# Normalising the attention output inside the last head, and one loop for projection, layer norm and gates

## The chip, the core and the metric

The kernel runs on one core of a Trainium2 chip. Its engines are TensorE (PE, matmuls and transposes into PSUM; its weight loads are a row of their own, PEld), VectorE (DVE), ScalarE (ACT), GpSimd (POOL) and SyncE (SP), which here only issues DMAs; ACT and POOL issue some too. Each engine runs its own instructions in order and waits on semaphores. The metric is the time of one execution on the device, in microseconds (us). The median of three timed runs of the kernel before is 2230.9 (2229.8 to 2233.19).

## What is computed

A block of a vision transformer with a mixture of experts, in float32. x is 48 x 48 tokens of 384 channels (2304 tokens), 12 heads of 32 channels, 8 experts of which each token takes 2:

```python
h = _ln_c(x)                                          # layer norm over channels
q, k, v = split_heads(h @ qkv_w + qkv_b)              # 12 heads x 2304 x 32
attn = (q * scale) @ k.T + rel_h + rel_w              # biases from q and two tables
out = softmax(attn) @ v
x = x + out @ proj_w + proj_b
t = _ln_t(x)
gates = softmax(t @ Wg + bg); topk_g, topk_i = top_k(gates, 2)
y_e = gelu(t @ W1[e] + b1[e]) @ W2[e] + b2[e]         # for the chosen experts
x = x + sum_e combine[:, e] * y_e
```

The softmax is split: attention sums unnormalised exponentials times v, with a column of ones in v that gives the row sums, and the division by these sums comes later. A float32 product is made of three fast ones: each operand is split into a rounded part (`_hi`) and the remainder (`_lo`), and hi x hi, hi x lo and lo x hi are summed.

## The kernel before

The phases are blocks of code one behind the other: q, k, v and the tables (`phase_qkv`, `phase_rel`), `phase_attention`, `phase_proj`, `phase_gates`, `phase_experts`. Between two phases all engines wait for each other.

**Attention** (from line 644) goes through 12 heads of 54 units each. A unit is one tile of 128 keys against a block of 768 queries (18 tiles x 3 blocks, `QB` = 768). For unit k of a head PE makes the scores of the unit three ahead (four matmuls, lines 860 and 863), ACT takes exp twice (`p_hi` rounded, `p_f` full, lines 930 and 936), the remainder `p_lo = p_f - p_hi` is made on DVE for two units out of three and on POOL for the third (line 722), and PE multiplies both parts by v (four matmuls, line 873). Beside this, PE makes the scores of the next head once more in another order for the row maxima (line 849) and DVE reduces them (line 974); in the last head this ends with unit 11. The maxima of a block are turned by PE, written to DRAM by SP and read back as a row of the query tile (`load_max`). At the end of each block ACT and DVE copy the result out of PSUM (`o_t`, lines 945 and 983), POOL joins its two halves (lines 821 and 823), and SP stores result and row sums to DRAM (`store`, lines 755 and 756: `o_d`, `sums_d`).

SP's order in the loop over heads is written out by hand: `rest(h)` loads the remaining keys and v of head h+1 and, as blocks of head h end, its query tiles (`load_query_rest`, lines 638 to 640), writes maxima and stores results; then `start(h+1)` waits for the first scores of head h+1, loads keys and queries of head h+2 (`load_hi`) and does `load_max(h+1, 2)`, whose maxima are turned in unit 14; only then comes `store(h, 2)`. SP waits in order: everything behind such a wait is later. After the last `rest` the kernel before loads the results of ten heads into SBUF (line 798), then stores the three blocks of head 11.

**Projection** (`phase_proj`, line 1028): all row sums are loaded as 128 x 216, inverted (line 1185), written to DRAM and read back as 12 rows. Then six blocks of 384 tokens: PE spreads the 12 rows over 384 channels by matmuls with a 0/1 matrix (line 1120), DVE multiplies (line 1164), ACT rounds (1158), DVE makes the remainder (1166), PE multiplies by the weights (27 matmuls, line 1132), DVE adds x + bias (line 1173; the bias was added by POOL, line 1112) and takes statistics (1180). x comes in three loads from SP. ACT and DVE split the projection's weights here (1153, 1187).

**Gates** (`phase_gates`, line 1201): one square root and reciprocal for all tokens (lines 1301, 1341), then six blocks: DVE normalises (1352), SP stores, PE transposes (1265), ACT rounds (1307), DVE makes the remainder (1360), PE multiplies by the gate weights (nine matmuls of 8 columns, line 1278), ACT adds the bias (1311). At the end 18 small transposes, softmax over eight gates, and the rank of each gate (lines 1380 to 1394), which the experts wait for.

## Time and profile before

| | |
|---|---|
| median of the timed runs | 2230.9 us |
| profiled execution, its own time | 2227.99 us |
| its span, first to last instruction | 2226.2 us |
| mean granted clock of PE | 0.945 |
| PE busy | 2092.3 us, 94% |
| DVE busy | 1773.6 us, 80% |
| ACT busy | 1650.6 us, 74% |
| POOL busy | 755.4 us, 34% |

Busy times are of one profiled execution, and all later times are microseconds from the start of its span. A row of the timeline gives start, duration, engine, line, operation, output and inputs, and how many instructions were merged; in square brackets stands how long the engine was idle before it and what released it. A granted clock of 1.00 is 2.4 GHz and 0.50 is 1.2 GHz. Matmuls are pipelined, so that the duration of one is longer than the distance to the next.

### The profile page before, as it was taken

How to read it: one execution, taken by the hardware profiler on the slowest of the kernel's cores; microseconds unless marked ns; L12 is line 12 of the kernel's file. 1: busy time of each engine (PE TensorE's matmuls, PEld its weight loads, DVE VectorE, ACT ScalarE, POOL GpSimd, SP SyncE). 2: the span in 40 equal slices, each digit the busy share in tenths (PEclk: the TensorE clock that was granted, in tenths of full speed). 3: DMA queues.
4: the chain of work that ended last, by engine and by line, in shares of the span. 5: the costliest groups of instructions: out<-in, count | busy, mean ns of one | idle time of the engine just before them, and what ended most of it. 6: DMA issues, size and time to landing. Idle time of an engine off the chain costs nothing. (4 is left out here: it accounts for less than half of the span.)

```text
span 2226.2 us, 38086 instructions
## 1 busy us (share of the span) xinstructions
PE 2092.3 (94%) x12644; PEld 1936.4 (87%) x12644; DVE 1773.6 (80%) x3334; ACT 1650.6 (74%) x2908; POOL 755.4 (34%) x519
## 2 busy tenths in 40 slices
PE   6977899999999999999999999675999999999997
PEld 6977788888888888888888888463999999999997
DVE  5667899998999999999999996476777777777774
ACT  3354488888888888888888889412787777778785
POOL 0060045544444454454445545511121221111211
PEclk9955599999999999999999999786999999999999
DMA  6889876554655556365545632323666767666774
GB/s 212 240 246 301 249 136 107 106 102 74 133 88 109 90 106 117 74 117 102 107 83 101 131 75 70 98 106 108 198 219 216 222 220 221 216 217 215 215 219 108
DMA packets 121594, 338.20 MB, mean 152 GB/s; under 512 B 17984, under 2 KB 57496, under 8 KB 114740
## 3 DMA queue, kind: packets, MB, share of 16 engines
q1 hardware_dynamic: 109152, 308.88, 53.9%
q0 software_dynamic: 10400, 19.87, 4.1%
q10 hardware_dynamic: 1920, 7.88, 1.3%
q8 instruction: 69, 1.13, 0.2%
q14 instruction: 53, 0.43, 0.1%
HBM read 269.62 MB, written 66.97 MB: 151 GB/s over the span
## 5 line engine op out<-in xcount | busy, mean ns | idle before, releaser
L974 DVE TENSOR_REDUCE mx<-ps_m 128x1 f32<-128x384 f32 x1212 | 642.1, 552 | 100.8 <-PE ps_m L849 95.4
L722 POOL TENSOR_TENSOR p_lo<-p_f,p_hi 128x768 fp32r<-128x768 f32 x216 | 401.1, 1857 | 680.7 <-ACT p_f L936 680.7
L930 ACT ACTIVATE p_hi<-ps_s 128x768 fp32r<-128x768 f32 x648 | 528.4, 815 | 139.2 <-PE ps_s L863 135.9
L936 ACT ACTIVATE p_f<-ps_s 128x768 f32<-128x768 f32 x648 | 525.1, 810 | 1.3 <-POOL p_lo L722 1.3
L722 DVE TENSOR_TENSOR p_lo<-p_f,p_hi 128x768 fp32r<-128x768 f32 x432 | 418.9, 970 | 31.7 <-ACT p_f L936 30.8
L849 PE MATMUL ps_m<-all_keys,query_hi 128*128 128x384 f32 x1212 | 409.1, 342 | 7.6 <-DVE mx L974 7.6
L1644 ACT CAST w_hi<-w_raw 128x384 fp32r<-128x384 f32 x600 | 290.3, 516 | 134.2 <-PE ps_o L1621 128.3
L1762 DVE TENSOR_TENSOR w_lo<-w_raw,w_hi 128x384 fp32r<-128x384 f32 x600 | 316.5, 555 | 76.9 <-ACT w_hi L1644 76.7
L860 PE MATMUL ps_s<-query_hi,all_keys 128*128 128x384 f32 x1296 | 336.0, 340 | 5.0 <-SPq L783 4.1
L873 PE MATMUL ps_o<-p_hi,val 128*65 128x384 f32 x1296 | 330.8, 336 | 1.9 <-POOL p_lo L722 1.7
L863 PE MATMUL ps_s<-query_rest,all_keys 121*128 121x384 f32 x1296 | 331.8, 337 | 0.0
L873 PE MATMUL ps_o<-p_lo,val 128*65 128x384 f32 x1296 | 331.7, 337 | 0.0
L849 PEld LDWEIGHTS ps_m<-all_keys,query_hi 128*128 128x128 f32 x1212 | 226.9, 188 | 45.4 <-DVE mx L974 21.4
L1580 POOL DMA_INDIRECT out<-y,to_i x50 | 80.2, 1604 | 522.6 <-ACT y L1676 361.3
L860 PEld LDWEIGHTS ps_s<-query_hi,all_keys 128*128 128x128 f32 x1296 | 231.7, 188 | 15.2 <-SPq L782 4.5
L863 PEld LDWEIGHTS ps_s<-query_rest,all_keys 121*128 121x128 f32 x1296 | 236.9, 189 | 0.0
L873 PEld LDWEIGHTS ps_o<-p_lo,val 128*65 128x65 f32 x1296 | 175.3, 135 | 50.2
L1621 PE MATMUL ps_o<-w_hi,h_hi 128*128 128x384 f32 x600 | 206.7, 344 | 0.0
L1621 PE MATMUL ps_o<-w_hi,h_lo 128*128 128x384 f32 x600 | 202.8, 338 | 0.0
L1621 PE MATMUL ps_o<-w_lo,h_hi 128*128 128x384 f32 x600 | 202.6, 338 | 0.0
L873 PEld LDWEIGHTS ps_o<-p_hi,val 128*65 128x65 f32 x1296 | 176.0, 136 | 29.4 <-POOL p_lo L722 4.2
L1798 DVE TENSOR_TENSOR h_lo<-h_f,h_hi 128x256 fp32r<-128x256 f32 x300 | 127.6, 425 | 42.8 <-ACT h_f L1670 37.5
(199 smaller groups left out, 2999.0 us busy)
## 6 DMA issues: line engine op xcount, KB each, us to landing
w_raw<-w_u SPq DMA_DIRECT2D x200, 576.0 KB, 4.8
query_rest<-rel_lo_d SPq DMA_DIRECT2D x36, 864.0 KB
query_rest<-q_hi_d SPq DMA_DIRECT2D x36, 576.0 KB
query_rest<-q_lo_d SPq DMA_DIRECT2D x36, 576.0 KB
rel_hi_d<-room SPq DMA_DIRECT2D x6, 2016.0 KB, 13.7
rel_lo_d<-out_lo SPq DMA_DIRECT2D x6, 2016.0 KB, 18.6
query_hi<-rel_hi_d SPq DMA_DIRECT2D x24, 432.0 KB, 18.8
v_d<-v_sb SPq DMA_DIRECT2D x6, 1170.0 KB, 8.0
```

The source lines that it names most:

```text
L722: engine.tensor_tensor(p_lo[r][:], p_f[idx % 2], p_hi[r][:].bitcast(F32), ALU.subtract).then_inc(lo_done(0, idx)[0], 1)
L849: pe.matmul(ps[:, c, 0:TB], query_hi[tp][:, tile], key_hi[tp][:, keys], start=True, stop=True).then_inc(mm_ok, 1)
L860: pe.matmul(ps_s[:, bank + c, 0:TB], key_hi[par][:, j * P:(j + 1) * P], query_hi[par][:, b * QB + c * TB:b * QB + (c + 1) * TB], start=Tru ...
L863: last = pe.matmul(ps_s[:, bank + c, 0:TB], key_rest[par][:, j * P:(j + 1) * P], query_rest[b][0:TOP, j // 3, c * TB:(c + 1) * TB], start= ...
L873: last = pe.matmul(ps_o[0:VW, c, 0:TB], val[par][:, j, :], part[r][:, c, :], start=(j == 0 and part is p_hi), stop=(j == TILES - 1 and par ...
L930: act.activation(p_hi[r][:], ps_s[:, bank:bank + 2, 0:TB], ACT.Exp).then_inc(hi_ok, 1)
L936: act.activation(p_f[idx % 2], ps_s[:, bank:bank + 2, 0:TB], ACT.Exp).then_inc(f_ok, 1)
L974: dve.tensor_reduce(mx[s // TILES][:, s // 3 % 6, col:col + 1], ps_m[:, c, 0:TB], AX.X, ALU.max).then_inc(mx_ok, 1)
L1621: mm = pe.matmul(ps_o[:, t, 0:C], v[w][:, f, cut], wt[w][:, f, :], start=(q + f + m == 0), stop=(q == QUARTERS - 1 and f == FC - 1 and m = ...
L1644: act.copy(hi[par][:, j % KC, :], raw[par][:, j % KC, :]).then_inc(whi_ok, 1)
L1762: low = dve.tensor_tensor(lo[par][:, k, :], raw[par][:, k, :], hi[par][:, k, :].bitcast(F32), ALU.subtract)
L1798: dve.tensor_tensor(h_lo[w][:, f, :], h_f[:, f, :], h_hi[w][:, f, :].bitcast(F32), ALU.subtract).then_inc(g_lo, 1)
```

## The change

- In head 10, SP loads the row sums of heads 0 to 9 (as 128 x 180) and their results behind `start(10)` and `store(9, 2)`, then the projection's weights; DVE inverts the sums behind unit 14 of head 10 (`FLAT_AT`), and SP writes the reciprocals to DRAM (`rec_d`).
- When the scores of head 10 are done, SP reads each of the ten rows of reciprocals back to 32 partitions (`load_spread`), into the tiles of keys and queries that head 10 no longer needs. Then come the store of head 10's last block, its sums (inverted on DVE in unit 13 of head 11), `load_max(11, 2)` and its spread. Blocks 0 and 1 of head 11 are stored, loaded back, inverted (units 29 and 47) and spread in the same way.
- In head 11 DVE copies the weights in rounded form (unit 8) and, from unit 14 to 31, one instruction per unit: for each of two groups of 128 channels and three blocks of 768 tokens a multiplication by the reciprocals, a rounding copy and a remainder. The third group's first block follows in units 36 and 37.
- POOL's joining of the last block of head 11, its store, its reciprocals and their way through DRAM move into the next phase.
- `phase_proj` and `phase_gates` become `phase_middle`: one loop over six blocks with product, x + bias, statistics, root, normalisation (now on ACT), transposes and logits. The matmuls that spread the reciprocals are gone. x comes in six loads, on ACT's queue, between `p_b` and the gate weights. The logits take six matmuls instead of nine (both parts of the gate weights side by side in 16 columns); the small transposes are made in each block; the table for Exp is loaded ahead by an extra instruction.

The diff, cut to its core (`HEADS` = 12, `QBLOCKS` = 3, `KC` = 3, `S` = 2304, `TB` = 384, `TPB` = 3):

```diff
+LAST = HEADS - 1
+FLAT_HEADS = HEADS - 2
+FLAT_AT = 14
+WEIGHTS_AT = 8
+TENTH_AT = 13
+PIECES_AT = 14
+OWN_AT = (29, 47)
+THIRD_AT = 36
+def load_own(sp, b, room, own, o_d, sums_d, ok):
+    cols = slice(b * QB, (b + 1) * QB)
+    sp.dma_start(own[:, b * R11:(b + 1) * R11],
+                 sums_d[LAST:LAST + 1, cols].rearrange("a (p n) -> (a p) n", p=HD)).then_inc(ok, 16)
+    sp.dma_start(room[LAST * HD - 2 * P:P, 2, cols], o_d[LAST * HD:C, cols]).then_inc(ok, 16)
+def load_spread(sp, h, cols, o_hi, rec_d, ok):
+    rows = slice(h * HD % P, h * HD % P + HD)
+    sp.dma_start(o_hi[h * HD // P][rows, cols].bitcast(F32), rec_d[h:h + 1, cols].broadcast_to([HD, cols.stop - cols.start])).then_inc(ok, 16)
 # phase_attention, sync
-            for h in range(HEADS - 1):
+            for h in range(FLAT_HEADS):
                 rest(h, h % 2)
             for g in range(2):
-                sp.wait_ge(ot_out[g], 32 + 32 * QBLOCKS * OALL_HEADS // 2)
+                sp.wait_ge(ot_out[g], 32 + 32 * 15)
+            sp.dma_start(rflat, sums_d[0:FLAT_HEADS, :].rearrange("h n -> (h n)").rearrange("(p n) -> p n", p=P)).then_inc(sums_in, 16)
             for c in range(KC):
...
+            sp.dma_start(w_raw, proj_w.rearrange("(k p) n -> p k n", p=P)).then_inc(w_in, 16)
+            sp.wait_ge(r_ok, 1)
+            sp.dma_start(rec_d[0:FLAT_HEADS, :].rearrange("h n -> (h n)").rearrange("(p n) -> p n", p=P), rflat).then_inc(rec_out, 16)
+            rest(FLAT_HEADS, 0, last=True)
+            sp.wait_ge(rec_out, 16)
+            sp.wait_ge(s_ok, UNITS * LAST)
+            for h in range(FLAT_HEADS):
+                load_spread(sp, h, slice(0, S), o_hi, rec_d, spread_in)
+            store(FLAT_HEADS, 0, 2)
+            sp.wait_ge(ot_out[0], 32 + 32 * 17)
+            sp.wait_ge(ot_out[1], 32 + 32 * 16)
+            sp.dma_start(tenth, sums_d[FLAT_HEADS:LAST, :].rearrange("a (p n) -> (a p) n", p=HD)).then_inc(sums_in, 16)
+            sp.dma_start(room[64:96, 2, :], o_d[FLAT_HEADS * HD:LAST * HD, :]).then_inc(all_in, 16)
+            sp.wait_ge(r_ok, 2)
+            sp.dma_start(rec_d[FLAT_HEADS:LAST, :].rearrange("a (p n) -> (a p) n", p=HD), tenth).then_inc(rec_out, 16)
+            load_max(LAST, 2)
+            sp.wait_ge(rec_out, 32)
+            load_spread(sp, FLAT_HEADS, slice(0, S), o_hi, rec_d, spread_in)
+            for b in range(2):
+                store(LAST, 1, b)
...
+                load_own(sp, b, room, own, o_d, sums_d, own_in)
+                sp.wait_ge(r_ok, 3 + b)
+                store_own(sp, b, own, rec_d, rec_out)
...
 # phase_attention, vector
+            def divided(k):
+                if k == WEIGHTS_AT:
+                    dve.wait_ge(w_in, 16)
+                    dve.wait_ge(pv_ok, UNITS * LAST + RING)
+                    dve.tensor_copy(w_hi, w_raw)
+                if k == TENTH_AT:
+                    dve.wait_ge(sums_in, 32)
+                    dve.reciprocal(tenth, tenth).then_inc(r_ok, 1)
...
+                n, phase = divmod(k - PIECES_AT, 3)
...
+                if phase == 0:
+                    dve.wait_ge(all_in, 16 * (KC if c < 2 else KC + 1))
+                    dve.wait_ge(spread_in, 16 * (FLAT_HEADS if c < 2 else HEADS))
+                    dve.tensor_tensor(room[:, c, cols], room[:, c, cols], o_hi[c][:, cols].bitcast(F32), ALU.mult).then_inc(of_ok, 1)
+                elif phase == 1:
+                    dve.wait_ge(of_ok, n + 1)
+                    dve.tensor_copy(o_hi[c][:, cols], room[:, c, cols]).then_inc(oh_ok, 1)
+                else:
...
+                    dve.tensor_tensor(o_lo[c][:, cols], room[:, c, cols], o_hi[c][:, cols].bitcast(F32), ALU.subtract).then_inc(ol_ok, 1)
...
+                    if h == FLAT_HEADS and k == FLAT_AT:
+                        dve.wait_ge(sums_in, 16)
+                        dve.reciprocal(rflat, rflat).then_inc(r_ok, 1)
+                    if last:
+                        divided(k)
 # phase_middle, tensor
+            for i in range(BLOCKS + 2):
+                if i < BLOCKS:
+                    product(i)
+                if i >= 2:
+                    logits(i - 2)
+                if 1 <= i <= BLOCKS:
+                    transposed(i - 1)
+                if i >= 2:
+                    by_token(i - 2)
 # phase_middle, scalar
+            act.dma_start(p_b[:], proj_b.rearrange("(a n) -> a n", a=1).broadcast_to([P, C])).then_inc(pb_in, 16)
+            for g in range(X_LOADS):
+                rows = slice(g * TILES // X_LOADS, (g + 1) * TILES // X_LOADS)
+                act.dma_start(x1[:, rows, :], x.rearrange("(t p) c -> p t c", p=P)[:, rows, :]).then_inc(x_in[g], 16)
+            act.dma_start(g_raw[:], gate_w.rearrange("(k p) n -> p k n", p=P)).then_inc(g_in, 16)
...
+            act.wait_ge(g_in, 16)
+            act.copy(g_both[:, :, 0:EXPERTS], g_raw[:]).then_inc(gw_hi_ok, 1)
+            act.wait_ge(gb_in, 16)
+            for i in range(BLOCKS + 2):
+                if i >= 2:
+                    logits_out(i - 2)
+                if i < BLOCKS:
+                    rooted(i)
+                if i == 0:
+                    rounded(1)
+                if i == BLOCKS:
+                    act.activation(warm[:], root[:, 0:1], ACT.Exp)
+                if 1 <= i <= BLOCKS:
+                    turned_hi(i - 1)
+                if i < BLOCKS:
+                    normalised(i)
+                if i == 2:
+                    rounded(2)
 # phase_middle, vector
+            dve.tensor_tensor(w_lo[:], w_raw, w_hi.bitcast(F32), ALU.subtract).then_inc(w_lo_ok, 1)
+            left(0)
+            for i in range(BLOCKS):
+                added(i, 0)
+                added(i, 1)
+                measured(i, 0)
+                added(i, 2)
+                measured(i, 1)
+                step(measured(i, 2))
+                normalised(i)
+                if i == 0:
+                    scaled(1)
...
+                    left(1)
+                if i:
+                    turned_lo(i - 1)
...
+                if i == 2:
+                    scaled(2)
+                    left(2)
+            turned_lo(BLOCKS - 1)
```

In `phase_middle`, `scaled`, `rounded` and `left` are the multiplication, rounding and remainder of a block of 768 tokens of the last channel group; `normalised` on DVE is the statistics chain of three tiles, on ACT the normalisation itself.

## Rows read from the trace of the kernel before

**Rows 1.** Windows: us; busy PE, PEld, DVE, ACT, POOL; clock; DMA share; GB/s.

```profile
1353.90:1414.60 60.70, 58.43 (x316) 46.00 (x314) 32.41 (x28) 55.85 (x80) 35.21 (x22) 1.00 0.17 55
...
1415.20:1521.80 106.60, 69.55 (x324) 52.48 (x324) 63.36 (x121) 21.45 (x24) 22.19 (x13) 0.76 0.34 117
```

**Rows 2.** Timeline at both ends of the middle stretch.

```profile
1414.65 0.55 DVE L983 COPY o_t<-ps_o 65x384 f32<-65x384 f32 x1 [3.31 <-PE ps_o L873]
...
1515.01 0.31 DVE L1380 TENSOR_REDUCE top<-ps_g 128x18 f32<-128x144 f32 x1 [4.01 <-PE ps_g L1292]
...
1519.41 2.09 DVE L1394 TENSOR_REDUCE rank<-beats 128x144 f32<-128x1152 f32 x1
...
1521.99 0.20 POOL L1543 MEMSET raw_ones<- 128x128 f32 x1 [69.08 <-POOLq L1203]
```

**Rows 3.** Windows with DMA at work.

```profile
1338.00:1342.00 4.00, 3.59 (x21) 2.95 (x20) 3.68 (x6) 3.13 (x5) 2.05 (x4) 1.00 0.73 92
...
1434.00:1436.00 2.00, 1.92 (x3) 0.46 (x2) 0.00 (x0) 0.00 (x0) 0.95 (x1) 0.50 1.07 404
```

**Rows 4.** DMA issues in the middle: size, median us from issue to landing.

```profile
rflat<-sums_d SPq DMA_DIRECT2D x1, 108.0 KB, 2.8
```

**Rows 5.** Groups by line in the middle: busy, mean ns, idle before.

```profile
L1173 DVE TENSOR_TENSOR x<-ps_y,x 128x384 f32 (+1 forms) x18 | 9.3, 550 | 2.5 <-PE ps_y L1132 2.5
...
L1180 DVE BATCH_NORM_STATS2 x_stats<-x (+1 forms) x18 | 8.9, 549 | 1.2 <-DVE x L1173 1.2
...
L1360 DVE TENSOR_TENSOR xt_lo<-ps_t,xt_hi 128x1152 f32 (+1 forms) x6 | 8.1, 1354 | 5.7 <-ACT xt_hi L1307 5.7
...
L1185 DVE RECIPROCAL rflat<-rflat 128x216 f32<-128x216 f32 x1 | 1.5, 1503 | 8.3 <-DMA rflat<-sums_d 8.3
...
L1336 DVE BATCH_NORM_AGGREGATE mv<-x_stats 128x2 f32<-128x6 f32 x18 | 1.3, 151 | 1.9 <-PEq L1034 1.9
...
L1301 ACT ACT_TABLE_LOAD x1 | 1.3, 1283 | 11.9 <-issue 11.9
```

**Rows 6.** Timeline of head 11, DVE and POOL.

```profile
1338.94 1.81 DVE L722 TENSOR_TENSOR p_lo<-p_f,p_hi 128x768 fp32r<-128x768 f32 x1
...
1355.94 0.96 DVE L722 TENSOR_TENSOR p_lo<-p_f,p_hi 128x768 fp32r<-128x768 f32 x1 [0.45 <-ACT p_f L936]
...
1372.13 1.85 POOL L722 TENSOR_TENSOR p_lo<-p_f,p_hi 128x768 fp32r<-128x768 f32 x1
...
1372.99 2.83 DVE L722 TENSOR_TENSOR p_lo<-p_f,p_hi 128x768 fp32r<-128x768 f32 x2 [1.70 <-ACT p_f L936]
```

**Rows 7.** Timeline of the projection loop, weight loads of three matmuls.

```profile
1481.10 0.54 PEld L1132 LDWEIGHTS ps_y<-pw_lo,o_hi 128*128 128x128 f32 x3
```

**Rows 8.** Chain of work, first and third group of expert matmuls.

```profile
1552.80 5.17 PE ps_h L1608 x27
...
1561.46 3.24 PE ps_h L1608 x27
```

**Rows 9.** Timeline of head 10, units 14 to 16.

```profile
1261.06 1.01 DVE L974 TENSOR_REDUCE mx<-ps_m 128x1 f32<-128x384 f32 x2
...
1262.85 0.34 PE L849 MATMUL ps_m<-all_keys,query_hi 128*128 128x384 f32 x1
...
1262.89 0.28 SPq L756 DMA_DIRECT2D sums_d<-o_t  x1
```

**Rows 10.** SP's waits: total us, times, longest.

```profile
SPq L803 <- DMA sums_d<-o_t: 1.2, 1, 1.2
```

**Rows 11.** Timeline of SP in head 10, last load before the spreads' place.

```profile
1328.76 0.36 SPq L640 DMA_DIRECT2D query_rest<-rel_lo_d  x1
```

**Rows 12.** DMA issues 1231 to 1236, behind the row loads.

```profile
all_keys<-k_hi_d SPq DMA_DIRECT2D x1, 288.0 KB, 15.0
```

**Rows 13.** DMA issues 1263 to 1267, alone and the next.

```profile
all_keys<-k_lo_d SPq DMA_DIRECT2D x1, 288.0 KB, 3.6
...
all_keys<-k_hi_d SPq DMA_DIRECT2D x1, 288.0 KB, 4.7
```

More of the change, by code:

```diff
@@ L777, in rest @@
                         store(h, par, b)
-                start(h + 1, 1 - par, h == HEADS - 2)
-                store(h, par, 2)
+                if not last:
+                    start(h + 1, 1 - par)
+                    store(h, par, 2)
             sp.sem_inc(hi_in[0], HI_LOADS)
@@ L834, in head @@
                         for c in range(2):
-                            if idx == TILES * (b + 1) + (1 + c) * POOL_EVERY - 1:
+                            if idx == TILES * (b + 1) + (1 + c) * POOL_EVERY - 1 and not (last and b == QBLOCKS - 1):
                                 joined(h, par, b, c)
@@ new lines, in normalised, with turned_hi @@
+            def normalised(i):
+                act.wait_ge(shift_ok, i + 1)
+                if i >= 2:
+                    act.wait_ge(xn_out[i % 2], 16 * (i // 2))
+                for t in range(TPB):
+                    tile = TPB * i + t
+                    last = act.activation(xn[i % 2][:, t, :], x1[:, tile, :], ACT.Identity, bias=shift[:, tile:tile + 1],
+                                          scale=rstd[:, tile:tile + 1])
+                last.then_inc(xn_ok, 1)
+            def turned_hi(i):
+                act.wait_ge(t_ok, i + 1)
+                if i >= 2:
+                    act.wait_ge(l_ok, i - 1)
+                act.copy(xt_hi[i % 2][:], ps_t[:, :, 0:TB]).then_inc(thi_ok, 1)
```

516 lines of the change are left out of this document (239 added, 277 removed).

## The prediction

> **What bounds the kernel now.** I read the stages first [rows 1]. In the later part of head 11 PE is busy 58.4 of 60.7 us at a granted clock of 1.00 (2.4 GHz): attention is bound by PE. Between the last head and the experts it is busy 69.6 of 106.6 us, of which much is at the lower level (1.2 GHz; the mean granted clock is 0.76), and no other engine is busier: that stretch is a row of dependent steps. Then the timeline of its two ends [rows 2]: the last output copy starts at 1414.65 and takes 0.55, so it ends at 1415.20; the rank ends at 1519.41 + 2.09 = 1521.50. The stretch to be shortened is **106.3 us**; the experts behind it stay as they are, and so does the phase change (0.49, 1521.50 to 1521.99).
>
> **What the new middle costs.** The change takes the block end's stores, the load of the sums, the reciprocal, its trip through DRAM and the spreading matmuls off this stretch, and joins two loops into one. What is left, counted from its start M:
> - ACT issues p_b, six x loads and then g_raw on one queue, and waits for g_raw before its first Sqrt. The square root, so DVE's statistics chain, so the first xnn, so `transposed(0)`, which stands in PE's order ahead of `product(2)`, wait for 3.75 MB. At 404 GB/s [rows 3] that is 9.3; with about 2.8 for issue and landing (a load of 108 KB takes 2.8 [rows 4]) it is 12.1. Bias, a small copy, the table load of 1.28 [rows 5] and the Sqrt: root ready at M+14.3.
> - Six DVE steps of 0.15 to 0.27 (1.2; the shortest kind is 0.15 [rows 5]), `scaled(1)` and `left(1)` at 0.95 each (the two-source pass over 768 columns [rows 6]), between them ACT's rounding, two thirds of a 1.35 pass [rows 5]: DVE goes on at M+18.4. ACT normalises three tiles (1.8, an estimate: the 1152 columns of a 1.35 pass in three instructions) beside `left(1)`; nine transposes at the low clock, 2.0: PE starts `product(2)` at M+21.2.
> - From there PE sets the pace. A product is 27 matmuls, three of which are paced by 0.54 of weight loads [rows 7]: 4.8. Two-part logits (6 instead of 9 matmuls, 1.05), nine transposes (1.1, a third of a matmul's columns each; 1.6 at the pace of the weight loads) and three small ones (0.2) make 2.35 more, a block 7.15. DVE needs 3 x 0.55 + 3 x 0.55 + aggregate, root and chain 2.0 + remainder 1.35 [rows 5] = 6.65: just below PE. Products 2 to 5 are four times 4.8 and three times 2.35, and 1.9 for the low clock at the start: after an idle stretch the granted clock was 0.50 [rows 3], and 27 expert matmuls took 5.17 when PE began, 3.24 later [rows 8]. M+49.5.
> - Behind the last product: DVE's last add, two statistics, aggregate, root, chain and the remainder of block 4, 5.0, and 1.2 as the adds before them come late too; logits and transposes 2.3; Exp's table, now loaded early but ahead of the last turn, 0.9 seen; rounding 1.1, remainder 1.35, logits on a sparse PE 1.3, bias 0.6, turn 0.3, sum of the two halves 0.5: 14.5. From the first maximum to the rank 1515.01 to 1521.50 [rows 2], 6.5. End at M+70.5.
>
> With the phase change and 1.0 for some ten hand-overs, 72.0. **Gain 34.3**. Bounds: 8 less if g_raw lands with the first x and blocks go at DVE's 6.65; 8 more if a block takes 8.5, with one late hand-over in each. So 26 to 42.
>
> **What attention pays.** Three things enter a stretch that is bound by PE, so none of it can give time back.
>
> First, **the wait in head 10**. DVE waits for the sums of ten heads behind unit 14 (FLAT_AT). SP loads them only after `load_max(10, 2)` and `store(9, 1, 2)`, and the trace shows these stores: the second is issued at 1262.89 + 0.28 [rows 9], such a store lands 1.2 after its issue ends [rows 10], the load takes 2.8 [rows 4]: 1267.2. DVE is done with unit 14 about 1261.6 (the second half of two reductions at 1261.06 [rows 9]). Behind its wait stand the row maxima, and PE cannot run the second next one, at 1262.85 [rows 9], without them; p_lo too is held. The reciprocal of 180 columns is 1.50 x 180/216 = 1.25 [rows 5], the reduction 0.5: PE resumes at 1269.0 in place of 1262.85, 6.2 lost, with 1.9 for the clock [rows 8] **8.1**. Bounds 5.6 (both ends early by one hand-over, clock kept) to 9. The stores, 3.6 MB of loads and `load_rest_keys` behind it on SP are then late by as much; they are needed 50 us later.
>
> Second, **the wait at unit 13 of head 11**. DVE waits for the sums of head 10. Their store is issued behind ten spreads of 288 KB, which are issued from 1329.1 on (behind the row loads that end at 1328.76 + 0.36 [rows 11]). That queue is busy to about 1340.9 already (share 0.73 of 1338 to 1342 [rows 3]). The same queue serves in order: a 288 KB load lands after 15.0 behind the row loads [rows 12], after 3.6 alone, and the next of its kind 1.45 later (4.7 + 0.35 - 3.6) [rows 13]. Ten at 1.45 to 1.6 take 14.5 to 16: 1356.5; the store 1.5, the load 2.8: 1360.8. DVE is there before 1355.94, where unit 14's p_lo starts [rows 6]. Less one unit of lead (1.4) and with 0.6 for the reciprocal: **4**. Bounds: 0 if spreads go at 404 GB/s (7.3, not 15), 12 if one DRAM row read 32 times goes at half.
>
> Third, **DVE's eighteen pieces in units 14 to 31**. POOL and DVE don't overlap on two-source passes: p_lo takes 0.96 alone, 1.81 when POOL is at its joining work, and two take 2.83 when they begin in POOL's p_lo of 1.85 [rows 6]. Three units are 60.7/42 x 3 = 4.3 [rows 1] (42 units from 12 to 53); two p_lo of DVE and one of POOL take 3.75 of it. A piece adds two two-source passes and a copy per three units: 1.9 + 0.55 more, 6.2 in all. Six times 1.9 is 11.4, the joining work of block 0 falls in two of these and adds 0.7 each, less a little overlap: **12**. The copy is the unknown: the trace has no DVE copy within SBUF; 0.95 as a two-source pass is its upper end, half of that its lower. Bounds of the whole: 2 if DVE and POOL overlapped (4.35 of DVE's work in 4.3), 16 if the copy is a full pass behind the lock too.
>
> A rule of the Trainium skill (SBUF — State Buffer, Who interferes with whom) speaks against this part: VectorE and GpSimd hold one port pair exclusively, and a copy of VectorE between SBUF tiles can enter a two-port mode that takes the pair as well. By that rule the copy is short but locked (6.2 a period); if it were full length and unlocked, 5.65, some 3 us less in all. The first half agrees with the 1.81 beside 0.96; the second no row shows.
>
> Small: the copy of the projection weights in unit 8, **0.8** (0.6 to 1.35) on a DVE that is full there, and the third part in units 36 and 37, **0.6**. The reciprocals for head 11 (24 columns) and its loads lie in slack: five units between the joining and the wait; were that cover gone, each would cost up to 5. The maxima of block 2 (`load_max(11, 2)`), moved behind the sums of head 10, are needed at unit 33, over 20 us later. POOL's last joining moves behind two blocks of x and ends at M+14; its DRAM trip ends at M+30, and the part that needs it, `product(4)`, comes later than M+35.
>
> **Sum.** -34.3 + 8.1 + 4 + 12 + 0.8 + 0.6 = **-8.8**. The profiled execution took 2227.99 (span 2226.2), 2.9 under the median of 2230.9; from the median, 2222.1.
>
> **Rivals.** (A) *Attention pays less*: spreads at the full rate and passes that overlap. For it: DMA engines reach 404 GB/s on other loads; against it: the 32-row loads at 1.45 each and the 1.81. Sum -34.3 + 8.1 + 0 + 4 + 1.4 = -20.8: 2210. The same side: g_raw comes early, 6 less: 2216. (B) *The loop is slower than its parts*: DVE and PE wait for each other in turn, block 8.5: +7 in all, about -2: 2229, no change. For it: PE's order has logits and transposes of older blocks between products; against: each is due two products earlier. (C) *Slower*: the spreads go at half the rate of plain loads. Place: DVE's queue at unit 13 of head 11, price 15 more; it turns the sign from 27 us for ten spreads on (16 are forecast) and gives +6: 2237. For it: they read one row of DRAM over and over; against: the row loads, which broadcast too, ran at the pace that I use.
>
> **How the numbers follow.** The forecast (gains of 4.5 to 14 us) has 0.45, A 0.2, B 0.18, C 0.17. A measurement of this kernel tells 0.2% (4.5 us) from no change. So faster 0.65, same 0.18, slower 0.17. Range 2208 to 2236: it leaves out the far ends of A and C.
>
> **What would show it.** Right: DVE idle 5 to 6 us behind unit 14 of head 10, released by the load of the sums, with a granted clock of 0.50 behind it; a second gap of DVE at unit 13 of head 11, released by a DMA; units 14 to 31 of head 11 at some 2 us; ACT's first Sqrt about 14 us into the middle; then blocks 7.1 apart. Wrong: no DVE gap in head 10, a spread of 0.7 us, or a middle over 80.

## The result and the profile after

The changed kernel takes 2223.4 us (median of six runs, 2220.5 to 2225.2), 0.9958 of the kernel before (95% interval 0.9945 to 0.9970): 0.42% faster, some 9.4 us of the 2233.2 that the kernel before took beside it (median of five). One execution of the kernel before, of 4103.8 us, is left out of that ratio. Its profiled execution took 2220.45 (span 2218.7), 7.5 us under the one before. The forecast was 2222.1.

The profile splits these 7.5 us. The marks are the starts of DVE's copies of the output o_t, one at the end of every block of every head, and the end of the rank.

Timeline of the changed kernel (start, duration, engine, line, operation, output and input, idle time before it): the last copies of heads 9, 10 and 11, the rank, and the first instruction of the experts.

```profile
1234.25 0.54 DVE L1087 COPY o_t<-ps_o 65x384 f32<-65x384 f32 x1
...
1337.75 0.54 DVE L1087 COPY o_t<-ps_o 65x384 f32<-65x384 f32 x1
...
1435.51 0.55 DVE L1087 COPY o_t<-ps_o 65x384 f32<-65x384 f32 x1 [3.29 <-PE ps_o L944]
...
1512.14 2.08 DVE L1476 TENSOR_REDUCE rank<-beats 128x144 f32<-128x1152 f32 x1
...
1514.74 0.20 POOL L1625 MEMSET raw_ones<- 128x128 f32 x1 [49.85 <-POOLq L1140]
```

| stage | before | after | difference | forecast |
|---|---|---|---|---|
| up to the end of head 9 (code not changed) | 1232.98 | 1234.25 | +1.3 | 0 |
| head 10 | 96.26 | 103.50 | +7.2 | +8.1 |
| head 11 | 85.41 | 97.76 | +12.4 | +17.4 |
| middle: end of the last copy to the end of the rank | 106.30 | 78.16 | -28.1 | -34.3 |
| from there to the end of the span | 704.7 | 704.5 | -0.2 | 0 |

The net comes out as forecast because two terms that were each too large by 5 to 6 us, one a cost and one a gain, cancel.

Where the 28.1 us of the middle come from can be read at PE's first matmul of the projection (`ps_y`), before and after:

```profile
1441.69 1.33 PE L1132 MATMUL ps_y<-pw_hi,o_hi 128*128 128x384 f32 x3
```

```profile
1436.44 0.62 PE L1273 MATMUL ps_y<-val,all_keys 128*128 128x384 f32 x2 [0.97 <-DVEq L1427]
```

It starts 26.5 us behind the end of the last copy before the change and 0.4 behind it after; from there to the end of the rank it is 79.8 and 77.8 us. So 26.1 of the 28.1 appear where the sums' trip, the reciprocal and the spreading stood, and only 2.0 in the loops themselves. This is a reading of two timelines: no run here joins the loops without moving the trip.

The windows that answer to [rows 1] (busy PE, PEld, DVE, ACT, POOL; clock; DMA share; GB/s) are blocks 1 and 2 of head 11 and the middle; a third lies behind DVE's wait in head 10:

```profile
1374.10:1435.50 61.40, 54.59 (x272) 38.78 (x272) 49.12 (x43) 49.52 (x68) 36.70 (x20) 1.00 0.03 9
1436.10:1514.50 78.40, 50.54 (x270) 43.92 (x270) 52.70 (x132) 26.82 (x43) 21.83 (x23) 0.81 0.42 144
1268.00:1270.00 2.00, 0.55 (x2) 0.46 (x3) 1.85 (x3) 0.00 (x0) 0.00 (x0) 0.50 0.88 364
```

In head 11 DVE is now busy 49.1 of 61.4 us (32.4 of 60.7 before) and PE less than before; in the middle PE does 270 instructions for 324, at a mean granted clock of 0.81 for 0.76.

**Head 10.** DVE's reductions, its wait for the sums, SP's load of them, PE's row maxima behind the wait (timeline).

```profile
1262.34 0.55 DVE L1045 TENSOR_REDUCE mx<-ps_m 128x1 f32<-128x384 f32 x1
1267.71 1.28 DVE L1101 RECIPROCAL room<-room 128x180 f32<-128x180 f32 x1 [4.81 <-DMA room<-sums_d]
...
1265.80 0.35 SPq L839 DMA_DIRECT2D room<-sums_d  x1
...
1269.45 0.69 PE L920 MATMUL ps_m<-all_keys,query_hi 128*128 128x384 f32 x1 [5.16 <-DVE mx L1045]
```

The wait is where the forecast put it [rows 9]; the load landed 1.9 us after its issue, not 2.8, and PE came back at a clock of 0.50 (third window above).

**Head 11.** The copy of the weights, the wait at unit 13, and one period of three units among the pieces (DVE first, POOL's low part beside it), in the timeline.

```profile
1356.51 2.04 DVE L1051 CAST val<-room 128x1152 fp32r<-128x1152 f32 x1
...
1367.52 0.59 DVE L1054 RECIPROCAL room<-room 32x72 f32<-32x72 f32 x1 [2.15 <-DMA room<-sums_d]
...
1391.36 0.95 DVE L766 TENSOR_TENSOR p_lo<-p_f,p_hi 128x768 fp32r<-128x768 f32 x1
1392.23 0.95 DVE L1078 TENSOR_TENSOR query_rest<-room,all_keys 128x768 fp32r<-128x768 f32 x1
1393.10 0.95 DVE L766 TENSOR_TENSOR p_lo<-p_f,p_hi 128x768 fp32r<-128x768 f32 x1
1393.97 2.59 DVE L1071 TENSOR_TENSOR room<-room,all_keys 128x768 f32<-128x768 f32 x1
1396.59 0.56 DVE L1074 CAST all_keys<-room 128x768 fp32r<-128x768 f32 x1
1397.06 0.95 DVE L766 TENSOR_TENSOR p_lo<-p_f,p_hi 128x768 fp32r<-128x768 f32 x1
...
1393.23 2.51 POOL L766 TENSOR_TENSOR p_lo<-p_f,p_hi 128x768 fp32r<-128x768 f32 x1 [3.20 <-ACT p_f L1007]
```

The period is 1397.06 - 1391.36 = 5.70 us. In the kernel before it was 4.22 where POOL had no joining work either (its low parts start at 1403.39, 1407.62 and 1411.84), and 4.5 on the mean of a block (27.1 us for 18 units). DVE has no gap in it now; the product that starts inside POOL's low part ends 0.8 us after it and takes 2.59, though it takes 0.95 alone.

**The middle.** ACT's cast of the gate weights and its first Sqrt; then DVE's chain, which begins beside POOL's bias additions; PE's second start; and the late store of normalised rows with ACT behind it (timeline).

```profile
1450.75 0.21 ACT L1359 CAST g_both<-g_raw 128x24 fp32r<-128x24 f32 x1 [14.76 <-DMA g_raw<-gate_w]
1450.98 1.28 ACT L1334 ACT_TABLE_LOAD   x1
1452.27 0.20 ACT L1334 ACTIVATE root<-veps 128x3 f32<-128x3 f32 x1
...
1453.97 0.92 DVE L1419 TENSOR_SCALAR nt<-nt 128x3 f32<-128x3 f32 x1
...
1456.71 1.82 DVE L1390 TENSOR_TENSOR room<-room,query_hi 128x768 f32<-128x768 f32 x1
...
1461.26 2.18 PE L1283 MATMUL ps_t<-ident,xnn 128*128 128x128 f32 x9 [11.47 <-ACT xnn L1342]
...
1467.86 0.30 SPq L672 DMA_DIRECT2D rec_d<-room  x1
...
1470.00 0.48 SPq L1235 DMA_DIRECT2D xn_d<-xnn  x1
...
1476.26 1.91 ACT L1342 ACTIVATE xnn<-x,shift,rstd 128x384 f32<-128x384 f32 x3 [3.91 <-DMA xn_d<-xnn]
```

POOL's last twelve additions run from 1451.93 to 1464.89. Small steps of 128 x 3 take 0.92 beside them and 0.17 afterwards (0.17 for the same L1419 at 1465.79).

### The profile page after: what moved, and what is told of

It reads as the page before. It is cut to its first block and busy times, and to the rows that moved or that the text cites. A ratio compares the mean times of both kernels' runs of the same rounds, so it can differ in the third digit from the quotient of the medians.

```text
span 2218.7 us, 37794 instructions
## 1 busy us (share of the span) xinstructions
PE 2080.8 (94%) x12590; PEld 1928.1 (87%) x12590; DVE 1793.0 (81%) x3371; ACT 1658.2 (75%) x2927; POOL 760.7 (34%) x529
## 5 line engine op out<-in xcount | busy, mean ns | idle before, releaser
L766 POOL TENSOR_TENSOR p_lo<-p_f,p_hi 128x768 fp32r<-128x768 f32 x216 | 410.2, 1899 | 695.5 <-ACT p_f L1007 695.4
L766 DVE TENSOR_TENSOR p_lo<-p_f,p_hi 128x768 fp32r<-128x768 f32 x432 | 420.9, 974 | 16.4 <-ACT p_f L1007 16.1
```

Of the source, the lines that this page charges most:

```text
L766: engine.tensor_tensor(p_lo[r][:], p_f[idx % 2], p_hi[r][:].bitcast(F32), ALU.subtract).then_inc(lo_done(0, idx)[0], 1)
```

## The experiments

All are edits of the changed kernel, but for e10_before_lows. Each is timed against the kernel before on its own chip. Up to the end of head 9 the code is the same in all of them, and this stretch alone scatters by 13 us between the profiled executions (1232.98 to 1245.83); so the table gives the stages too. Where an edit does not touch them, head 10 took 103.3 to 104.7 us, head 11 97.55 to 97.76, the middle 77.4 to 78.2.

| kernel | head 10 | head 11 | middle | median | ratio to before (95%) |
|---|---|---|---|---|---|
| after | 103.50 | 97.76 | 78.16 | 2223.4 | 0.9958 (0.9945 to 0.9970) |
| e1_flat | 99.39 | 97.55 | 77.90 | 2217.1 | 0.9935 (0.9921 to 0.9948) |
| e2_pieces | 103.30 | 95.86 | 77.99 | 2222.5 | 0.9963 (0.9949 to 0.9976) |
| e3_lows | 104.09 | 97.10 | 77.41 | 2223.0 | 0.9964 (0.9950 to 0.9977) |
| e4_own | 103.63 | 97.74 | 76.07 | 2219.7 | 0.9951 (0.9938 to 0.9965) |
| e5_gate | 104.47 | 97.56 | 78.23 | 2228.2 | 0.9971 (0.9960 to 0.9982) |
| e6_hold | 104.43 | 97.65 | 72.79 | 2224.9 | 0.9953 (0.9940 to 0.9967) |
| e7_paced | 104.64 | 85.51 | 77.68 | 2215.7 | 0.9915 (0.9902 to 0.9929) |
| e8_all | 98.69 | 84.94 | 70.87 | 2205.2 | 0.9869 (0.9852 to 0.9887) |
| e9_x3 | 104.72 | 97.55 | 79.66 | 2234.7 | 0.9985 (0.9971 to 0.9998) |
| e10_before_lows | 97.03 | 82.00 | 105.13 | 2234.5 | 0.9991 (0.9979 to 1.0003) |
| e11_all_x3 | 98.68 | 84.90 | 73.12 | 2209.4 | 0.9886 (0.9862 to 0.9910) |

### e1_flat: the wait in head 10

```diff
-FLAT_AT = 14
+FLAT_AT = 19
```

> The reciprocal of the first ten heads' sums moves from unit 14 to unit 19 of head 10 (FLAT_AT), and nothing else. Theory: in the changed kernel DVE stood idle 4.81 us there for a load that had landed by 1267.7, and the row of maxima behind it carried PE into a slow stretch; head 10 was 7.2 us longer than before. Five units are about 7 us of ACT's work, so the load is there first: DVE's gap is gone, head 10 is 7 us shorter, the time falls from 2223.4 to about 2216.5. Rival 1: the 1.9 MB that SP loads beside the units is what slows head 10, not the wait; then the time stays within 1.5 us of 2223.4. Rival 2: SP's wait for the reciprocal now holds the loads of head 11's low keys and of its first queries by about 3.5 us, and PE waits at the start of head 11 instead: the gain is 3.5 or less, about 2220.

Head 10 became 4.1 us shorter, not 7. DVE's timeline there:

```profile
1279.54 1.27 DVE L1101 RECIPROCAL room<-room 128x180 f32<-128x180 f32 x1
1280.72 0.49 DVE L1045 TENSOR_REDUCE mx<-ps_m 128x1 f32<-128x384 f32 x1
1281.14 2.40 DVE L766 TENSOR_TENSOR p_lo<-p_f,p_hi 128x768 fp32r<-128x768 f32 x1
```

The gap is gone, so the wait was real and cost 4.1. What stays (99.39 - 96.26 = 3.1) is not that wait. Of it 2.4 lie in the block with the reciprocal (34.51 against 32.10): the pass takes 1.27, and the p_lo behind it ran 1.45 longer than its 0.95, as it now began inside a low part of POOL (1280.89 to 1282.72). That these two make the 2.4 is argued from their lengths. The other 0.7 lie in the last block (32.83 against 32.11), and e10_before_lows, whose head 10 is that of the kernel before, shows as much there (32.86). Rival 1, by which nothing would be gained, is out; head 11 is unchanged, so rival 2, with its wait at the head's start, is out too.

### e2_pieces: one piece to every second unit

```diff
+STEP = 2
-THIRD_AT = 36
+THIRD_AT = 50
...
-                n, phase = divmod(k - PIECES_AT, 3)
-                if 0 <= n < 2 * QBLOCKS:
+                at, off = divmod(k - PIECES_AT, STEP)
+                n, phase = divmod(at, 3)
+                if off == 0 and 0 <= n < 2 * QBLOCKS:
```

> The eighteen pieces of the last head run one to every second unit (units 14 to 48) rather than one to every unit (14 to 31), and the third part at units 50 and 51. In the changed kernel units 20 to 31 took 5.71 us for three, against 4.3 for three where ACT sets the pace, and the pieces cost about 8.5 us. Theory (DVE is full: two lows of 0.95, three pieces of 0.82 on the mean, and 1.65 us in which an instruction of DVE waits for POOL's): with half the pieces per unit DVE has 1.90 + 1.23 + 1.65 = 4.8 us of work to 4.3, so 0.5 us are lost in each of twelve periods, 6 in all: 2.5 us faster, about 2221. Rival 1: once DVE has slack, the time in which it waits for POOL overlaps with ACT's work, and the pieces are hidden whole: 8 us faster, 2215. Rival 2: each piece costs its own time wherever it stands, since the lows behind it are late by it: no change, 2223.

Head 11 is 1.9 us shorter, near the theory (2.5) and too small for the timed runs to show: 1.1 of it in block 0, which holds one piece fewer, and 0.8 in blocks 1 and 2 together, which take 30.73 and 30.50 us in place of 34.63 and 27.35. The pieces are not hidden by thinning them out, so rival 1 is out: both blocks are still about 3.5 us over the kernel before. A piece costs somewhat less, 0.39 us (7.1 for eighteen in these two blocks) against 0.50 (7.5 for fifteen in block 1 of the changed kernel). That weakens rival 2, a fixed price for each piece, and does not exclude it.

### e3_lows: POOL out of the last head

```diff
+FROM = 15
...
+            if h == LAST and idx >= FROM:
+                return lo_dve, ...
...
-                    if idx < UNITS:
+                    if idx < UNITS and not (last and idx >= FROM):
                         low(pool, ...)
...
-... and idx % POOL_EVERY < POOL_EVERY - 1:
+... and (idx % POOL_EVERY < POOL_EVERY - 1 or last and idx >= FROM):
                         low(dve, ...)
```

> From unit 15 of the last head on DVE makes every low part, also the third that POOL made; the pieces stand as in the changed kernel. Theory: what makes the pieces dear is that an instruction of DVE beside POOL's low part is held for the rest of it (2.60 us for a product that takes 0.95 alone), 1.65 us in three units, while POOL takes 0.95 us of work off DVE. Without POOL, DVE has three lows of 0.95 and three pieces of 0.82, 5.3 us to three units, against 5.71 measured: 0.4 us in each of six periods, 2 to 2.5 us faster, about 2221. Rival: the long instructions are an accident of the records or come from something else, and POOL's share is a help: 0.95 us more for DVE in each of six periods, 5.7 us slower, about 2229. The Trainium skill, SBUF — State Buffer, Who interferes with whom, has VectorE and GpSimd share one pair of ports that one of them holds at a time; it goes with the theory.

The sum moved little (97.10, 0.7 less where 2 to 2.5 were expected), but both halves of the theory show in it. DVE's timeline, then POOL's:

```profile
1386.15 0.94 DVE L1074 TENSOR_TENSOR room<-room,all_keys 128x768 f32<-128x768 f32 x1
1387.02 0.94 DVE L769 TENSOR_TENSOR p_lo<-p_f,p_hi 128x768 fp32r<-128x768 f32 x1
1387.88 0.54 DVE L1077 CAST all_keys<-room 128x768 fp32r<-128x768 f32 x1
1388.35 0.94 DVE L769 TENSOR_TENSOR p_lo<-p_f,p_hi 128x768 fp32r<-128x768 f32 x1
1389.22 0.94 DVE L1081 TENSOR_TENSOR query_rest<-room,all_keys 128x768 fp32r<-128x768 f32 x1
1390.09 0.94 DVE L769 TENSOR_TENSOR p_lo<-p_f,p_hi 128x768 fp32r<-128x768 f32 x1
1390.96 0.94 DVE L1074 TENSOR_TENSOR room<-room,all_keys 128x768 f32<-128x768 f32 x1
...
1403.28 0.29 DVE L1062 RECIPROCAL room<-room 32x24 f32<-32x24 f32 x1 [7.43 <-DMA room<-o_d]
...
1378.46 17.74 POOL L895 COPY o_low<-o_t 32x384 f32<-32x384 f32 x1 [10.73 <-DVE p_lo L769]
```

With one low part more, DVE does the same three units in 1390.96 - 1386.15 = 4.81 us, not 5.70: every instruction at its length alone. But now POOL is shut out. Its copy, 0.49 us elsewhere, took 17.74 and ended only when DVE fell idle; the store that hangs on it came late, and DVE waited 7.43 us for the last head's own sums. So the cost of the pieces is for the most part the contention of the two engines, and it can fall on either of them. Why POOL came through none of the 21 boundaries between DVE's instructions here is not shown: in the changed kernel DVE had no gap either from 1385.65 to 1405.48, and POOL's low parts within it took 2.5 us each, only 0.7 over their usual 1.85.

### e4_own: what stands behind the trip through DRAM in the middle

```diff
                     left(1)
+                    dve.wait_ge(own_in, 32)
+                    cut = slice(2 * R11, 3 * R11)
+                    dve.reciprocal(rec_own[:, cut], rec_own[:, cut]).then_inc(r_ok, 1)
...
-                if i == 1:
-                    dve.wait_ge(own_in, 32)
-                    ...
```

> In the middle stretch the reciprocal of the last head's third block of sums moves on DVE from behind block 1's chain to the end of block 0's. In the changed kernel SP stood at its store from 1454.6 to 1467.9, with the stores of the first normalised rows behind it; the first of these was issued at 1470.0, and ACT's third normalisation waited for it 3.9 us (until 1476.3), DVE then 4.2 us behind ACT's rounding. Theory: SP is free at about 1461.5, the store of block 0's rows lands before 1472, ACT's wait goes, DVE's gap with it, and the time falls by about 4 us to 2219.5. Rival 1: the two stores of SP are paced by their own length (6.9 us to land, three of them close together), so that ACT still waits some 2 us: 2221.5. Rival 2: PE's matmuls of block 2 and 3 are late anyway, since PE runs at half clock until it has worked for some us, and the gain is under 1 us: 2223.

ACT's wait for the store is gone and DVE's gap of 4.24 us is down to 0.91, but the middle is 2.1 us shorter, not 4 (76.07). The expectation had no name for the limit that took over. PE, starts of products 3 and 4:

```profile
1473.39 0.62 PE L1273 MATMUL ps_y<-val,all_keys 128*128 128x384 f32 x2
...
1480.59 0.62 PE L1273 MATMUL ps_y<-val,all_keys 128*128 128x384 f32 x2
```

From here on a block is 7.20 us of PE without a gap. In the changed kernel PE had stood idle for only 2.5 us around ACT's wait (1.29, 0.63 and 0.61 in three places), since it still had product 3 in hand; the rest of the wait had been covered.

### e5_gate: the gate weights by another queue

```diff
-            act.dma_start(g_raw[:], ...)     # and g_b
...
             load_spread(sp, LAST, query_block(1), o_hi, rec_d, spread_in)
+            sp.dma_start(g_raw[:], ...)      # and g_b
```

> The two gate loads (weights of 12 KB, biases) go out on SP's queue at the start of the middle stretch rather than on ACT's behind 3.75 MB of x and the bias of the projection. In the changed kernel the gate weights landed at 1450.7, 14.4 us after the phase began; ACT's first Sqrt, ready to go at 1448.5, stood behind their cast and ran at 1452.3, with its table load behind the cast too. Theory: the weights are there within 5 us, the Sqrt runs at 1450.0 on the same scale, PE comes back 2.3 us sooner and the time falls by 2 us, from 2223.4 to about 2221.5. Rival 1: on the way the load shares the transfer engines with x in any case and comes late again (x was 8.3 us from issue to landing): no gain, 2223. Rival 2: DVE's small steps after the root take 0.92 us rather than 0.17 as long as POOL adds the bias (until 1464.9), and an earlier start leaves more of them in that stretch: gain 1 us or less, 2222.5.

No gain: 78.23. ACT's timeline shows where it went.

```profile
1456.77 1.28 ACT L1334 ACT_TABLE_LOAD   x1 [6.78 <-DVE veps L1414]
...
1473.42 1.91 ACT L1342 ACTIVATE xnn<-x,shift,rstd 128x384 f32<-128x384 f32 x3 [2.86 <-DVE shift L1421]
...
1482.91 1.90 ACT L1342 ACTIVATE xnn<-x,shift,rstd 128x384 f32<-128x384 f32 x3 [3.54 <-DMA xn_d<-xnn]
```

The weights are early, the table load now waits for block 0's sums, and PE comes back 3.1 us sooner (22.1 after the end of the last copy, 25.2 before). Then ACT waits 2.86 for DVE's chain of block 1, which now falls beside POOL's additions, and 3.54 for the late store. Rival 2 is half right. That the wait for the store, which e4_own takes away, eats the rest is argued from these rows; e8_all, below, bears it out.

### e6_hold: POOL's additions out of the way of DVE's chain

```diff
                 pool.wait_ge(x_in[b], 16)
+                if b == 2:
+                    pool.wait_ge(ol_ok, 2)
+                if b > 2:
+                    pool.wait_ge(shift_ok, b - 1)
```

> POOL's additions of the projection's bias to x wait: block 2's until DVE has done block 0's chain and the remainder behind it, those of blocks 3 to 5 until the chains of blocks 1 to 3. In the changed kernel POOL added without a break from 1442.9 to 1464.9, and DVE's stretch from the reciprocal at 1452.5 to block 1's sums at 1461.1 took 8.6 us: five steps of 0.92 that take 0.17 later on, a product of 1.82 (0.95 later), a split of 0.97, a remainder of 1.72 (0.96 later). Theory (these are held by POOL's additions): the stretch takes 3.5 us, ACT's first normalised rows and PE's second start come about 4 us sooner (PE came back at 1461.3), and the time falls by 3 to 4 us, to about 2220. Rival: the steps are slow because each is the first of its kind, or from x's transfers; they stay at 0.92, and the additions of blocks 2 to 5, later by up to 10 us, hold DVE's sums of block 2 as well: no gain or up to 3 us slower, 2223 to 2226. The Trainium skill, SBUF — State Buffer, Who interferes with whom, has the two engines take turns at one pair of ports, which goes with the theory.

The middle is 5.4 us shorter (72.79), a little more than expected. DVE's steps:

```profile
1462.18 0.17 DVE L1423 TENSOR_SCALAR nt<-nt 128x3 f32<-128x3 f32 x1
...
1462.66 0.95 DVE L1394 TENSOR_TENSOR room<-room,query_hi 128x768 f32<-128x768 f32 x1
...
1465.38 1.02 DVE L1407 TENSOR_TENSOR x<-ps_y,x 128x384 f32<-128x384 f32 x2
```

From the reciprocal at 1461.58 to block 1's sums at 1465.38 it is 3.8 us in place of 8.6, with POOL's work put off and nothing else changed. The rival is out. The timed ratio moved by less (0.9953), within what the unchanged stretch ahead scatters by; the stage carries the verdict.

### e7_paced: no low parts for POOL, and a gap for it among the pieces

```diff
 (as e3_lows)
-TENTH_AT = 13
-PIECES_AT = 14
-OWN_AT = (29, 47)
-THIRD_AT = 36
+TENTH_AT = 20
+PIECES_AT = (14, 15, 16, 17, 18) + tuple(range(24, 37))
+OWN_AT = (31, 49)
+THIRD_AT = 44
```

> As e3_lows (DVE makes every low part of the last head from unit 15), and the pieces leave POOL a gap: five at units 14 to 18, thirteen at 24 to 36, with the tenth's reciprocal at unit 20 rather than 13, the own blocks' at 31 and 49, the third part at 44 and 45. In e3_lows fifteen instructions of DVE without a break, each at its length alone (0.94, 0.54), kept pace with ACT (4.3 us for three units), but POOL's copy of 32 x 384 took 17.74 us there, and DVE then waited 7.43 us for the load that hangs on it. Theory: the pieces cost next to nothing once POOL makes no low part, and what was left was that one wait and the tenth's. The last head's units 17 to 53 take 26 to 27 us for eighteen, against 34.6 and 27.4; with the tenth's wait gone the last head is 10 to 11 us shorter than in the changed kernel: 2212.5. Rival 1: POOL's copy and sum are kept out by DVE's lows alone, land late again, and one of the waits for the own sums comes back with 3 to 7 us: 2217. Rival 2: the ten spreads, not the tenth, end the wait ahead of unit 14's piece, and 2 us stay: 2214.5.

(The three units that the expectation puts at 4.3 us took 4.81 in e3_lows, as above.) Head 11 is 12.3 us shorter, as long as before the change (85.51 and 85.41); the timed ratio falls from 0.9958 to 0.9915. POOL's copy took 1.57 us, not 17.74, and both waits of DVE for sums are gone:

```profile
1385.64 1.57 POOL L895 COPY o_low<-o_t 32x384 f32<-32x384 f32 x1 [9.38 <-DVE p_lo L769]
```

### e10_before_lows: POOL's share without any pieces

The edit is that of e3_lows, on the kernel before.

> The kernel before the change, with one edit: from unit 15 of the last head on DVE makes every low part, also POOL's third. There are no pieces here, so it prices POOL's share alone. In the kernel before, eighteen units of the last head's second and third block took 27.1 us each; in e3_lows the third block, with no pieces, took 25.71. Theory: POOL's low part of 1.85 us, behind which PE's product and one exponential wait, and which holds DVE beside it, is what makes the pace 27.1; with DVE alone (0.95 of 1.43 us a unit) both blocks take about 25.5 us, and the last head is 3 us shorter: 2228 to 2230.9 before. Rival: ACT's two exponentials set 27.1 and e3_lows's third block was short because work had been held up ahead of it: no change in the second block.

Head 11 takes 82.00 us, 3.4 less than before; the second and third block 25.83 and 25.31. The windows of blocks 1 and 2, which answer to the first row of [rows 1]:

```profile
1365.30:1416.40 51.10, 50.14 (x280) 40.99 (x278) 35.85 (x37) 48.75 (x71) 8.39 (x8) 1.00 0.20 63
```

PE does 280 instructions in 51.1 us, 5.48 a us, against 316 in 60.7, 5.21, at the same clock. (The timed ratio, 0.9991, is too wide to tell 3.4 us from nothing.) PE "busy 58.4 of 60.7" was no proof that PE was the bound. It also prices the pieces without POOL: 85.51 - 82.00 = 3.5 us for all that was added to head 11.

### e9_x3 and e11_all_x3: x in three loads

```diff
-        X_LOADS = BLOCKS
+        X_LOADS = BLOCKS // 2
...
-                pool.wait_ge(x_in[b], 16)
+                pool.wait_ge(x_in[b // 2], 16)
```

> One part of the change taken back: x comes in three loads of 1152 KB rather than six of 576 KB. In the changed kernel POOL's first addition waited 6.4 us for the first load, and block 0's chain then waited until 1450.7 for the gate weights, 2.2 us behind its own readiness (1448.5). x moved at some 380 GB/s, so half a megabyte more is 1.6 us more for the first load. Theory: block 0's sums are ready 1.6 us later, at 1450.1 on that scale, still ahead of the gate weights: the middle stretch stays at 78.2 within 0.7 us, time 2223.4. Rival: a larger load lands only as a whole and shares its engines with those behind it (8.3 us from issue to landing at 576 KB), the first addition comes 4 us later, and the middle takes 80 us: 2225.5.

> The same on e8_all, whose gate weights come early and whose first Sqrt waits for block 0's sums alone. Theory: without that cover the 1.6 us of the larger first load show in full; the middle stretch goes from 70.9 to 72.5 us. Rival 1: the first load comes 4 us later and the middle takes 75 us. Rival 2: PE, at half clock when it starts, makes up for it, or the rest of x (which comes no later) does: 71.

POOL's first addition, with the three loads and then with six (timelines of e9_x3 and of the changed kernel):

```profile
1457.42 2.91 POOL L1253 TENSOR_TENSOR x<-x,p_b 128x384 f32<-128x384 f32 x3 [8.40 <-DMA x<-x]
```

```profile
1442.86 2.95 POOL L1253 TENSOR_TENSOR x<-x,p_b 128x384 f32<-128x384 f32 x3 [6.42 <-DMA x<-x]
```

The wait is 2.0 us longer. In e9_x3 the first Sqrt came only 0.4 later behind the last copy's end, so the gate weights do hide the larger load there, as the theory says; still the middle is 1.5 us longer (79.66), which is the rival's 80 and not the theory's 78.2 within 0.7. A likely cause, not tested by itself, is that POOL's additions, now later, lie beside more of DVE's steps: the first product of block 0's chain (L1417) takes 0.88, not 0.27, that of block 1's 0.47, not 0.16. Without that cover, in e11_all_x3, the middle goes from 70.87 to 73.12: 2.25, near the 1.6 expected. So the six loads are worth about 2 us in the middle. The timed ratio of e9_x3 is worse by more (0.9985 for 0.9958, some 6 us). In its profiled execution head 9 ended 11.6 us later than in the changed kernel, with the same code up to there; what made the timed ratio worse is not shown.

### e8_all: what the experiments point to

e7_paced with the edits of e1_flat, e4_own, e5_gate and e6_hold, and WEIGHTS_AT = 50.

> e7_paced, with the reciprocal of the ten heads at unit 19 of head 10 (as e1_flat), the copy of the projection's weights at unit 50 rather than 8, the own reciprocal of the third block in block 0 (as e4_own), the gate loads on SP's queue (as e5_gate) and POOL's additions held (as e6_hold). Theory: the gains lie in different stretches and add up where they do not share a wait: 4 in head 10, 10 to 11 and 1.4 in head 11, and in the middle PE comes back 6 us sooner and is then without a gap: about 2201. Rival: in the middle PE, at 7.2 us a block from its second start on, is not the only bound; held additions or x's loads give 3 us less there: 2204. Rival 2: head 11 starts with a wait that the moved reciprocal put there, or the spreads are late for unit 14: 2206.

2205.2 us, 0.9869 (0.9852 to 0.9887): faster than both kernels, 1.3% under the one before. Head 10 gave 4.8, head 11 12.8, the middle 7.3. Each stage gave at least what the theory counted on, and of the rivals' waits the trace has little: DVE waits 0.7 us for a spread in head 11, PE 0.6 for DVE between two blocks of the middle. Still the time is 4 us above the expected 2201, in the range of both rivals, and the stages' sum, 24.9, is more than the timed ratios show (0.9958 - 0.9869 is 20 us). What the 5 us are is not shown; the unchanged stretch alone scatters by more. e5_gate's edit, worth nothing alone, counts here: PE's second start comes 20.1 us behind the last copy's end, against 21.8 in e6_hold and 25.2 in the changed kernel, and no wait for a store stands behind it.

## Why the prediction was right, and where it was not

**The sign and the size of the sum** were right (-8.8 forecast, -7.5 in the profile, of which +1.3 is the scatter of the unchanged stretch). The size is luck: attention cost 5.9 us less than forecast and the middle took 6.2 more, and the two errors have different causes.

**"The wait in head 10", 8.1.** Right in place and nearly in size (7.2). The mechanism is only part of it: 4.1 is the wait with its clock; of the other 3.1, 2.4 come with the pass itself wherever it stands, and 0.7 the kernel before shows too (e1_flat). The load took 1.9, not the 2.8 of [rows 4].

**"The wait at unit 13 of head 11", 4.** Right in place and cause; the gap was 2.15 and cost 2.2. The estimate of the ten spreads and of the store behind them held: from the first issue to the landing of the sums' store 28.0 us (1337.73 to 1365.75), 28.9 forecast (1329.1 to 1358.0). The mis-sized part is when DVE would get there: the weights' copy had held it up by 1.4 (0.8 forecast, upper bound 1.35), since it took 2.04 beside POOL. Both prices are read from how much later than before the same p_lo of DVE starts: 8.5 us ahead of the copy, 9.9 behind it (1354.53 and 1364.41), 12.1 behind the wait (1355.94 [rows 6] and 1368.04).

**"Eighteen pieces", 12.** Mis-sized: about 8.5, made up of 7.5 in block 1 (34.63 against 27.10) and 0.9 in the units before it. The third part cost 0.3 (block 2: 27.35 against 27.06), where 0.6 was forecast. A period took 5.7 us, not 6.2; and the 4.3 it was set against is a misreading, as 60.7 us hold about 40 units, not 42, and the mean of three was 4.5. So the price of a period came out at 1.4 (8.5 over six), not 1.9. The mechanism (DVE and POOL do not overlap on such passes) is shown by e3_lows, e7_paced and e10_before_lows; the copy alone takes 0.56, near the lower end of its bounds, and 1.26 to 2.08 when it meets POOL. By the rule of the Trainium skill (SBUF — State Buffer, Who interferes with whom) a copy of VectorE between SBUF tiles can enter a two-port mode and takes the shared pair; both durations agree with it. Of a VectorE instruction with two inputs in SBUF the same section says that it contends with a GpSimd instruction that reads SBUF, and of the shared pair that it is an exclusive lock; the product of 2.59 beside POOL's low part of 2.51 agrees. The copy of 17.74 is more than waiting out one instruction, as 22 of DVE's ran meanwhile.

**"Attention is bound by PE ... so none of it can give time back."** This step failed. e10_before_lows takes 3.4 us out of head 11 without touching PE's work, and e7_paced gives back all that the change had cost there. What the runs showed in its place: in the last head, once its row maxima are done, the pace hangs on POOL's third of the low parts, not on PE.

**The middle, 72.0.** Mis-sized: 78.2. With M = 1436.35, the phase's first issue, `product(2)` started at M+26.8, not M+21.2, and product 5 ended at M+57.0, not M+49.5; the tail was as forecast. Three steps:
- "Root ready at M+14.3": the Sqrt ended at M+16.1. The cause was as named: the gate weights landed behind x.
- "Six DVE steps of 0.15 to 0.27 ... DVE goes on at M+18.4": M+24.7. This is the step that cost most. It took the durations from [rows 5] and [rows 6], where POOL was idle or the step was alone; the change itself puts POOL's bias additions beside them, and e6_hold shows 4.8 us of it (8.6 against 3.8). The same contention had been charged in head 11 and was forgotten here.
- "Its DRAM trip ends at M+30, and the part that needs it, `product(4)`, comes later": it was later (the last load of the trip was issued at 1469.18, M+32.8), but `product(4)` later still (M+44.1). The need was judged rightly, and that was beside the point. The prediction looked at who needs the trip, not at what stands behind it on SP: the stores of normalised rows, without which ACT cannot reuse its buffer. ACT waited 3.91 us for the first of them; taking the wait away gave 2.1 (e4_own).

**"A block 7.15", set by PE**: 7.20 in e4_own, once the wait was gone. In the changed kernel products 2 to 5 start at 1463.10, 1470.93, 1480.40 and 1488.38, 7.8, 9.5 and 8.0 apart: with a mean of 8.4, rival B's size came, but not by its mechanism of two engines waiting in turn; it is the low clock in the first (granted 0.50 from 1461 to 1463, 0.62 from there to 1465; 7.9 in e4_own as well) and the late store in the others. **The tail**, 14.5 + 6.5: from the end of product 5 (1493.33) to the end of the rank 20.9.

Rival C (spreads at half rate) did not come. Of rival A only the size of its first half came, attention cheaper by 5.9 us: the spreads kept the forecast pace, and the passes did not overlap.

## What to carry to other kernels

A work item that moves to DVE must be priced beside what POOL does at that very time, in every stretch where the two meet, and POOL's help can be a loss where DVE has slack (3.4 us in the last head): take the two-engine price, then look whether POOL is needed at all. When a trip through DRAM moves, ask what stands behind each of its waits in the queue, not only when its data are due. A first fix that gives nothing (e5_gate) may be worth its full price once the next wait is gone, so test the fixes together before any of them is dropped.

## What the runs showed of the hardware that was not expected

- In e3_lows 22 DVE instructions one behind the other without a pause, with sources and results in SBUF, held a POOL copy of 32 x 384 elements, 0.49 us alone, for 17.74 us. That every run of this kind does so is not shown (see there).
- The toll beside POOL does not depend on the size of DVE's instruction: 0.17 became 0.92 for 128 x 3 elements beside additions of about 1 us, and 0.95 became 2.59 beside a low part of 2.51. The product ended 0.8 us behind that low part, about its own length, so the toll seems to be the time until the other engine's instruction ends.
- Not every DVE instruction pays it. Beside the same additions of POOL (1451.93 to 1464.89) RECIPROCAL took 0.17 us, the aggregate 0.31 for three and the sums x + y with a source in PSUM 1.01 for two, as without them (0.18, 0.31 and 1.01).
- A store of 3 KB behind ten reads on the same queue, each of which spreads one row of DRAM over 32 partitions (288 KB), landed only 17 us after its issue (1348.79 to 1365.75). The share of the DMA engines was 0.98 to 1.11 from 1338 to 1362.
